# A feed-forward block computed transposed, and attention weights transposed by VectorE and DMAs instead of TensorE

**Profile.** The page is one execution under the profiler, slowest core; times in us unless marked ns, Lnnn a source line. Parts: engine busy times, 40 slices in busy tenths (PEclk is TensorE's granted clock), DMA queues, the critical chain, the costliest instruction groups (busy, mean ns, idle before and its releaser), DMA issues. The chain is left out here.

```text
span 3365.5 us, 161808 instructions
## 1 busy us (share of the span) xinstructions
PE 3244.6 (96%) x64406; PEld 2382.4 (71%) x64406; DVE 2574.7 (77%) x3610; ACT 2387.6 (71%) x4352; POOL 2484.7 (74%) x2081
## 2 busy tenths in 40 slices
PE   5589999999999999999999999999999999999996
PEld 4247777777777777777777777777777777777775
DVE  5268787787878778787787878778787877878784
ACT  2257777777777777777777777777777777777774
POOL 2567777777777777777777777777777777777773
PEclk8789999999999999999999999999999999999998
DMA  5022222232222232222222222222222222222221
GB/s 143 27 64 64 62 62 58 59 91 61 65 62 59 58 84 68 62 65 60 59 76 76 60 62 65 58 78 74 59 63 62 62 70 82 58 59 64 63 60 50
DMA packets 156366, 221.85 MB, mean 66 GB/s; under 512 B 31099, under 2 KB 56841, under 8 KB 156325
## 3 DMA queue, kind: packets, MB, share of 16 engines
q1 hardware_dynamic: 156324, 221.31, 24.6%
HBM read 28.20 MB, written 4.24 MB: 10 GB/s over the span
## 5 line engine op out<-in xcount | busy, mean ns | idle before, releaser
L487 POOL TENSOR_TENSOR rsum<-rsum,rn 128x1024 f32<-128x1024 f32 x384 | 726.7, 1903 | 415.5 <-DVE rn L948 415.4
L479 POOL TENSOR_TENSOR rsum<-prod 128x512 f32<-128x512 f32 x768 | 971.8, 1276 | 40.1 <-DVE prod L925 28.3
L925 DVE TENSOR_TENSOR prod<-gp,tables 128x1024 f32<-128x1024 f32 x768 | 920.0, 1218 | 58.1 <-ACT sq L655 44.5
L1207 PE MATMUL gp<-wqkv,yT 128*128 128x512 f32 x1536 | 800.2, 603 | 1.5 <-DVE prod L925 0.9
L655 ACT ACTIVATE sq<-gp 128x512 f32<-128x512 f32 x768 | 459.6, 598 | 171.0 <-PE gp L1207 146.4
L493 POOL TENSOR_TENSOR pr<-pr,pinv 128x1024 f32<-128x1024 f32 x192 | 365.2, 1902 | 211.4 <-DVE pinv L971 211.4
L663 ACT ACTIVATE qT<-tp 128x512 f32<-128x512 f32 x384 | 229.3, 597 | 394.3 <-PE tp L1217 394.0
L1217 PEld LDWEIGHTS tp<-ident,rsum 128*128 128x128 f32 x3072 | 368.6, 142 | 163.0 <-ACT qT L663 63.6
L932 DVE TENSOR_REDUCE n<-sq 128x16 f32<-128x1024 f32 x384 | 457.2, 1211 | 23.6 <-ACT sq L655 23.6
L1217 PE MATMUL tp<-ident,rsum 128*128 128x128 f32 x3072 | 468.9, 276 | 5.4 <-POOL rsum L487 4.0
L1262 PEld LDWEIGHTS zp<-wo,oT 128*128 128x128 f32 x3072 | 375.3, 193 | 92.4 <-issue 91.7
(11 more groups left out here) (234 smaller groups left out, 4826.6 us busy)
## 6 DMA issues: line engine op xcount, KB each, us to landing
vw<-v SPq DMA_DIRECT2D x1152, 128.0 KB, 2.3
vw<-v SPq DMA_DIRECT2D x576, 64.0 KB, 2.0
wqkv<-in_L_ffn_Wqkv SPq DMA_DIRECT2D x24, 256.0 KB, 3.6
wqkv<-in_L_ffn_Wqkv SPq DMA_DIRECT2D x6, 512.0 KB, 4.4
wo<-in_L_ffn_Wo SPq DMA_DIRECT2D x24, 128.0 KB, 2.9
x<-in_L_attn_x SPq DMA_DIRECT2D x4, 512.0 KB, 8.0
out<-x SPq DMA_DIRECT2D x4, 512.0 KB, 4.5
vw<-in_L_ffn_W SPq DMA_DIRECT2D x1, 2046.0 KB
```

Of the source, the lines that this page charges most:

```text
L479: nc.gpsimd.tensor_tensor(rsum[:, c].rearrange("p (h x d) -> p h x d", x=2, d=DH // 2), straight, crossed[:, :, ::-1, :], ALU.add).then_in ...
L487: nc.gpsimd.tensor_tensor(both, both, rn[:, 2 * i * HPC:(2 * i + 2) * HPC, None].to_broadcast([P, 2 * HPC, DH]), ALU.mult).then_inc(rot_do ...
L925: nc.vector.tensor_tensor(prod[:, c % 2].rearrange("p (w h d) -> p w h d", w=2, d=DH), G[c % 2][:, None, :].to_broadcast([P, 2, CH]).rearr ...
L1207: last = mm(G[c % 2], yT[:, s, 0:P], wqkv[:, CHUNK_COL[c]:CHUNK_COL[c] + CH], start=True, stop=True)
```

**Old kernel.**

- median of 3 runs (lowest, highest): 3366.18 us (3363.25, 3371.04)
- profiled execution: time, span: 3367.3 us, 3365.5 us
- busy: TensorE (PE): 3244.6 us, 96%
- busy: VectorE (DVE): 2574.7 us, 77%
- busy: ScalarE (ACT): 2387.6 us, 71%
- busy: GpSimd (POOL): 2484.7 us, 74%
- GpSimd's gating product `hm` (341 elements), one: 911 ns
- VectorE's passes over 1024 elements, one: 1209 to 1225 ns
- DMA, share of its 16 engines: 24.6%

**Reference program.**

```python
def attn_layer(x, Wqkv, qs, ksc, Wo):          # x is shift_tokens(x)
    q, k, v = split(x @ Wqkv)                   # 16 heads of 64
    q = rotary(l2norm(q) * qs); k = rotary(l2norm(k) * ksc)
    return local_attention(q, k, v) @ Wo        # softmax over 64 keys for each of 32 queries
def ffn_layer(x, g, bln, W1, b1, W2, b2):       # x is shift_tokens(x)
    xn = (x - mean) / sqrt(var + 1e-05) * g + bln
    a, gate = split(xn @ W1 + b1)               # 341 each
    return a * gelu(gate) @ W2 + b2
for i in range(6):
    x = attn_layer(shift_tokens(x), ...) + x
    x = ffn_layer(shift_tokens(x), ...) + x
```

**Patch.**

- P: VectorE transposes the normalised P in blocks of 32 by 32 (`p_turn`), and eight DMAs for each tile move the blocks to where the product with the values reads them (`p_move`); before, TensorE transposed and ScalarE copied. The value windows are placed by 4 or 5 DMAs a tile instead of 8 or 10.
- Feed-forward: a DMA shifts the tokens in SBUF; VectorE sums, GpSimd centres, ScalarE squares, GpSimd scales. The result is transposed once, and the up projection has W1's columns on partitions. GELU adds its bias as it reads PSUM, and one VectorE operation adds the other bias and multiplies. There is no centring product and no transpose of the hidden rows.
- Newton's step for the l2 norms moves from VectorE to GpSimd, as four operations.
- The feed-forward block runs three frames behind instead of two, and the order of work in each engine's frame is rewritten. The setup no longer folds the centring into W1, and all biases are made in one go.

```diff
@@ sync
+            def p_move(q, s):
+                sp.wait_ge(pv_done, q * 2 + (s + CR))
+                sp.sem_inc(pw_free, 1)
+                sp.wait_ge(tr_done, q * 2 + (s + 1 + CR))
+                for w in range(WINS):
+                    for half in range(2):
+                        low = w // 2 * BAND + half * WIN
+                        sp.dma_start(pw[low:low + WIN, w % 2], pT[w * WIN:(w + 1) * WIN, half]).then_inc(pw_in, 16)
+            def ffn_shift(q):
+                sp.wait_ge(x_upd, q * 2 + (2 + CR))
+                sp.dma_start(xy[1:P, :, 1, :], xy[0:P - 1, :, 2, :]).then_inc(f_sh, 16)
+                sp.dma_start(xy[0:1, 1, 1, :], xy[P - 1:P, 0, 2, :]).then_inc(f_sh, 16)
@@ gpsimd
+            def newton(q, s):
+                tile = q * 2 + s
+                pool.wait_ge(y0_done, tile + (1 + CR))
+                nc.gpsimd.tensor_tensor(nt[:], z0[:], z0[:], ALU.mult).then_inc(na_done, 1)
...
+                nc.gpsimd.tensor_tensor(rn[:], nt[:], z0[:], ALU.mult).then_inc(rn_done, 1)
+            def ffn_centre(q):
+                pool.wait_ge(f_su, q + (1 + CR))
+                nc.gpsimd.tensor_tensor(nmf[:], suf[:], neg_inv[:, 0:1].to_broadcast([P, TPB]), ALU.mult).then_inc(f_nm, 1)
...
+                nc.gpsimd.tensor_tensor(yn[:], yf, nmf[:, :, None].to_broadcast([P, TPB, D]), ALU.add).then_inc(f_ce, 1)
+            def ffn_normalise(q):
...
+                nc.gpsimd.tensor_tensor(yn[:], yn[:], rsf[:, :, None].to_broadcast([P, TPB, D]), ALU.mult).then_inc(f_yn, 1)
-            def ffn_gated(q, s):
...
-                nc.gpsimd.tensor_tensor(hm[:, s], ha[:, s], gg[:, s], ALU.mult).then_inc(f_hm, 1)
@@ scalar
-            def pt_copy(q, s):
...
-            def ffn_h_copy(q, s):
...
+            def ffn_gelu(q, L):
...
+                for c, (_, size) in enumerate(FCH):
...
+                    last = nc.scalar.activation(ggT[0:size, c, :], src, ACT.Gelu, bias=b1T[0:size, at_tile(L), 3 + c:4 + c].rearrange("p l c -> p (l c)"))
@@ vector
+            def p_turn(q, s):
+                dve.wait_ge(norm_done, q * 2 + (s + 1 + CR))
+                dve.wait_ge(pw_in, (q * 2 + s) * MOVES + CR)
+                nc.vector.transpose(pT[:].rearrange("p k (h j) -> p h k j", j=WIN), pr[:, s].rearrange("p c (a k j) -> p (c a) k j", a=2, j=WIN)).then_inc(tr_done, 1)
+            def ffn_sums(q):
...
+                nc.vector.tensor_reduce(suf[:], yf, AX.X, ALU.add).then_inc(f_su, 1)
+            def ffn_gated(q, c, L):
+                size = FCH[c][1]
+                src = PO[1][:, c * S:(c + 1) * S] if c < 2 else T[0:size, S:2 * S]
+                return nc.vector.scalar_tensor_tensor(out=hmT[0:size, c, :], in0=src, scalar=b1T[0:size, at_tile(L), c:c + 1].rearrange("p l c -> p (l c)"),
+                                                      in1=ggT[0:size, c, :], op0=ALU.add, op1=ALU.mult)
@@ tensor
-            def p_turn(q, s):
...
-            def ffn_centred(q):
...
-            def ffn_h_turn(q, s):
...
+            def ffn_up(to, first, c):
+                at, size = FCH[c]
+                return mm(to[0:size], w1c[:, first + at:first + at + size], ynT[:], start=True, stop=True, skip_group_check=True)
```

More of the change, by code:

```diff
@@ L32 @@
 KQ = 4
-AHEAD = 2
+AHEAD = 4
 LOADED = 3
-WO_LOADS = 64
+WO_LOADS = 16
 MASKED = -1.0e25
@@ L176, in build @@
         wmod_in = sem("wmod_in")
-        w1_out, b1_out = ([sem(f"{n}{i}") for i in range(2)] for n in ("w1_out", "b1_out"))
+        w1_out = [sem(f"w1_out{i}") for i in range(2)]
         wq_in = [sem(f"wq_in{k}") for k in range(KQ)]
@@ L250, in _ @@
         def _(sp):
-            for s in vw_in:
+            for s in vw_in + [pw_in, f_sh]:
                 sp.sem_inc(s, CR)
@@ L334, in layer_loads @@
[L334 to L343, removed]
-                    bands(q, 0)
[L345 to L367, removed]
+                for w in range(1, WINS):
+                    low = w // 2 * BAND
+                    sp.dma_start(vw[low:low + BAND, s, w % 2], v[(w - 1) * WIN:(w + 1) * WIN, s]).then_inc(vw_in[s], 16)
+                sp.dma_start(vw[WIN:BAND, s, 0], v[0:WIN, s]).then_inc(vw_in[s], 16)
@@ new lines, in next_wo, with next_w1, next_w2, begins @@
+            def next_wo(q):
+                sp.wait_ge(wo_done, q * 2 + CR)
+                load_wo(q // B)
+            def next_w1(q):
+                sp.wait_ge(f_gw, q + CR)
+                load_w1(q // B)
+            def next_w2(q):
+                sp.wait_ge(f_z, q * 2 + CR)
+                load_w2(q // B)
+            def begins(p):
+                return isinstance(p, int) and 0 < p < DEPTH * B and p % B == 0
+            def frame(q):
+                ahead, new, one, two = (has(q + 1), has(q), has(q - 1), has(q - 2))
+                if one:
+                    bands(q - 1, 1)
+                    p_move(q - 1, 0)
+                if two:
+                    if begins(q - 2):
+                        next_w1(q - 2)
+                if one:
+                    if begins(q - 1):
+                        next_wo(q - 1)
+                if two:
+                    ffn_shift(q - 2)
+                if ahead:
+                    if begins(q + 1):
+                        next_qk(q + 1, 0)
+                        next_qk(q + 1, 1)
+                if new:
+                    bands(q, 0)
+                if ahead:
+                    if begins(q + 1):
+                        next_qk(q + 1, 2)
+                        next_qk(q + 1, 3)
+                        next_v(q + 1)
+                if one:
+                    p_move(q - 1, 1)
+                if two:
+                    if begins(q - 2):
+                        next_w2(q - 2)
@@ L375, in _ @@
                 sp.wait_ge(w1_out[i], 16 * DEPTH // 2)
-                sp.wait_ge(b1_out[i], 16 * DEPTH // 2)
             sp.wait_ge(zeroed, 2)
+            load_w1(0)
+            load_wo(0)
+            load_w2(0)
+            q = -1
             for L in range(DEPTH):
[L379 to L382, removed]
+                loop = max(L * B + 3, 2)
+                end = (L + 1) * B - 1
+                for f in range(q, loop):
+                    frame(f)
+                with sp.Fori(loop, end) as f:
+                    frame(f)
+                q = end
+            for f in range(q, DEPTH * B + 2):
+                frame(f)
             for i in range(4):
@@ L505, in ffn_residual @@
                 pool.wait_ge(f_fin, q * 2 + FR)
-                nc.gpsimd.tensor_tensor(xb[:], xf[:], b2all[:, at_tile(layer_of(q)), :].to_broadcast([P, TPB, D]), ALU.add).then_inc(f_xb, 1)
-            def ffn_gated(q, s):
-                pool.wait_ge(f_gelu, q + (1 + CR))
-                pool.wait_ge(f_hab, q * 2 + (s + 1 + CR))
-                pool.wait_ge(f_hT, q * 2 + (s - 1 + CR))
-                nc.gpsimd.tensor_tensor(hm[:, s], ha[:, s], gg[:, s], ALU.mult).then_inc(f_hm, 1)
+                nc.gpsimd.tensor_tensor(xb[:].rearrange("p t (a d) -> p t a d", a=2), xf, b2all[:, at_tile(layer_of(q)), :].rearrange("p l (a d) -> p l a d", a=2).to_broadcast([P, TPB, 2, D // 2]), ALU.add).then_inc(f_xb, 1)
             def frame(q):
-                ahead, new, one, two = (has(q + 1), has(q), has(q - 1), has(q - 2))
+                ahead, new, one, two, three = (has(q + 1), has(q), has(q - 1), has(q - 2), has(q - 3))
                 if one:
+                    newton(q - 1, 0)
+                    rotary_sum(q - 1, 0, 2)
+                    rotary_sum(q - 1, 0, 3)
+                    rotate(q - 1, 0, 0)
+                    rotate(q - 1, 0, 1)
+                if new:
+                    load_x(q, 1)
+                if two:
+                    normalise(q - 2, 1)
+                if one:
+                    rotary_sum(q - 1, 1, 0)
+                    rotary_sum(q - 1, 1, 1)
+                    rotary_sum(q - 1, 1, 2)
                     rotary_sum(q - 1, 1, 3)
+                    newton(q - 1, 1)
                     rotate(q - 1, 1, 0)
+                if three:
+                    ffn_centre(q - 3)
+                if one:
                     rotate(q - 1, 1, 1)
@@ L645, in _ @@
                     s_key_copy(g + 2)
-                if g == GROUPS - 2:
-                    s_weights(1)
-            for L in range(2, DEPTH):
-                s_weights(L)
+            s_bias()
             def square(q, s, c):
@@ L724, in ffn_gelu @@
                 nc.scalar.preload_act_table_set("natural_log_exp_and_others")
-            def ffn_h_copy(q, s):
-                act.wait_ge(f_hT, q * 2 + (s + 1 + CR))
-                act.wait_ge(f_z, q * 2 + (s - 1 + CR))
-                nc.scalar.activation(hT[:, s, :], T[:, 0:3 * P], ACT.Copy).then_inc(f_hTc, 1)
             def frame(q):
-                ahead, new, one, two = (has(q + 1), has(q), has(q - 1), has(q - 2))
+                new, one, two, three = (has(q), has(q - 1), has(q - 2), has(q - 3))
@@ new lines, in frame @@
+                if one:
+                    square(q - 1, 1, 0)
```

(232 more changed lines are left out.)

507 lines of the change are left out of this document (152 added, 355 removed).

**Outcome.** Slower: a run takes 0.86% more time than it did.

The changed kernel took 3396.23 us (median of 4 runs, 3394.23 to 3398.75) against 3366.66 us for the kernel before (4 runs): ratio 1.0086, 95% interval 1.007 to 1.0102. It is slower by 0.9%, where 3100 us was forecast.

A forecast was written before the change was run, and what follows sets the result against it. TensorE, busy for all of the steady 300 us, was taken to set the pace. Four fifths of a net 317 us, 255 us, came off 3366 us, setup and deeper pipeline about cancelling; stated as 3100 us, range 3025 to 3210.

The forecast's parts named there:

- 255 us were forecast: TensorE over the whole kernel: about four fifths of a net 317 us less work, counted as 255 us saved.
- work taken off it shortens the frame until another engine fills it: TensorE in the steady part: it sets a frame's pace, so less work there shortens the frame; 33.3 to some 30.6 us.
- 365.9 us of busy time: TensorE: transposes of P (199.1 us), of gated hidden rows (101.4 us) and the centring product (65.4 us) go.
- 49 us more: Up projection on TensorE: 1152 records of 256 columns at an estimated 305 ns, 351 us, 49 us more than before.
- the 15 us of the setup: Setup before the layers: loses its serial weight folding, perhaps 15 us; a pipeline one frame deeper costs about as much.
- The rival that was named: GpSimd's Newton steps wait for ScalarE's guess, rotations come later; frame 1.5 us longer, about 3500 us; slower by over 0.2%: 0.07.
- GpSimd's load: GpSimd per frame: grows from 24.6 to about 26.5 us and fits the shorter frame with little slack.
- VectorE was to stay level: VectorE per frame: bias operations and Newton steps go, transposes of P and gating come; about level at 25 us.

**Why the prediction was wrong.**

- **The main cause: the work taken off TensorE was real, and its time came back as waits in the same frame.** A frame is the work on one batch element of one layer; there are 96. Read from the start of one piece to the start of the next, TensorE has 2.83 us less to do in a frame, 272 us over 96 frames; 255 us were forecast. But the frame went from 32.65 to 32.77 us. The trace shows 1.98 us of waits at four places where there were none; from 240 to 3300 us they add up to 69.0, 39.9, 36.6 and 35.9 us. The other 1.0 us (32.77 - (32.65 - 2.83) - 1.98) is inside the busy time: pieces beside a wait take longer (a group of four transposes between two waits 0.66 us instead of 0.44, a chunk, that is 512 columns of the queries, keys or values, 0.96 us after a wait instead of 0.86), and short holds hide under modelled ends. They were not added up piece by piece. The step that failed is "work taken off it shortens the frame until another engine fills it". No engine filled: VectorE was busy for 252.86 and GpSimd for 243.77 of 300 us. A frame is a loop of handovers between in-order engines, and the loop became the limit first.
- **One of the waits is shown by itself.** The up projection was moved into the PSUM banks of the product of P and the values, so that this product waits for ScalarE's table load (1.28 us), GELU and VectorE's gating of another batch element, 0.76 us a frame. With GELU replaced by a function of the loaded table the kernel took 3323.49 us instead of 3396.23, and 72.7 us / 96 = 0.76 us. The same replacement in the kernel before changed nothing (3366.93 us, ratio 0.9992). The Trainium skill ("ScalarE: Activation LUTs", What ACT_TABLE_LOAD costs) gives about 1283 ns for a load; the trace agrees, with 1283 ns for the mean of 96. The page adds a drain of about 1380 ns for each switch; the trace shows none behind the load, as GELU starts 0.02 us after it ends (1626.50 + 1.28 = 1627.78, and 1627.80), and none ahead of it, as ScalarE's operation before it ends at 1626.48.
- **The other three waits are one knot, at the boundary between two elements.** In the old order an element's first chunk and the next one into the same bank started 5.32 us apart (1601.32 and 1606.64), and the time between was filled: a transpose of hidden rows, a chunk, the down projection, a product with the values and a group of transposes. That gave ScalarE and VectorE time to square the first chunk and to multiply it, after which the bank is free. In the new order only one chunk and one group of transposes (0.86 + 0.44 us) stand there, against a round trip of 2.32 us from the end of the first chunk to the start of the next in its bank (1609.41 to 1611.73). Several chains end there within half a microsecond. Taking seven eighths of VectorE's transposes out changed nothing (3397.8 us), taking the Newton step out changed nothing (3398.65 us), and both together with the table loads (3323.47 us) gave no more than the loads alone. Only when ScalarE's copy of the values out of PSUM was also put ahead of its guess of the norms, and the first product halved, did the time fall further, to 3273.46 us, with TensorE busy for 294.96 of 300 us. So 123 us of the 272 came back by edits that leave TensorE's instructions alone. These edits also leave work of the other engines out, the last two were not measured apart, and what holds the rest stays open.
- **The size of the saving came out near by luck in part.** The removed transposes and the centring product were counted at 365.9 us of busy time, but hold TensorE for 3.00 us a frame, 288 us; the up projection was to cost 49 us more and costs 0.17 us a frame, 16 us. Counting four fifths of the net 317 us made up for both. The sum (3366 - 255, with the 15 us of the setup and those of the deeper pipeline cancelling) gives 3111 us and not the 3100 stated, and the steady frame before was 32.65 us, not 33.3; neither matters beside a saving that did not come.
- **The rival that was named did not hold.** It was that GpSimd's Newton steps hold up the rotations and, with the DMAs for P in the chain, make a frame 1.5 us longer. GpSimd's four Newton operations do come in order behind ScalarE's guess and take 0.24 to 0.25 us each, as estimated; but without the step the kernel is as slow (3398.65 us), and TensorE waits for the DMAs that move P for 3.8 us in the whole run. GpSimd's load, forecast at 26.5 us a frame, is 243.77/300 x 32.77 = 26.6.
- **VectorE was to stay level; it rose** from 238.15 to 252.86 us in 300. The transposes took 1.23 us, as estimated. What was missed is the lower bound on the norms (`n2g`), 619 ns instead of 224, twice a frame, and the sums of 0.39 us. What `n2g` costs the kernel is open: with seven eighths of the transposes left out, the chain to the waiting chunk ran through it (0.72 us, then the guess of the norms and the copy of the values), and no run gave it its old form back.
- **Start and fill were mis-sized.** The setup was to lose about 15 us and the pipeline, one frame deeper, to cost as much. The layers start 7.7 us earlier, but from there the first tile takes 126.4 us instead of 93.9 to come through: 32.5 us, a whole frame. The net 24.8 us is most of the measured loss of 29.6 us; with frames as long as before there was nothing to pay it back.

**What to carry to other kernels.**

An engine that is busy all the time sets the pace only as long as its order of work hides every handover; before counting work off it as time, look at what the removed pieces stood between, and at which PSUM banks the rest now shares. Work of the busy engine between a matmul and the next one into the same bank must be at least as long as that bank's way through the other engines (here 2.32 us). When cutting the last releaser of a wait brings nothing, another chain ends just behind it: cut them together before judging either, and count a deeper pipeline as one more frame of fill.

**What was not expected of the hardware.**

The lower bound on the norms works on 128 x 32 elements and took 224 ns in the kernel before, as an operation on one tile in SBUF and a constant. Written with a second tile in SBUF it took 619 ns on average. VectorE and GpSimd in order of time, changed kernel:

```profile
1605.78 0.72 DVE L953 TENSOR_TENSOR n2g<-n,tiny 128x32 f32<-128x32 f32 x1
```

```profile
1603.83 2.62 POOL L516 TENSOR_TENSOR rsum<-prod 128x512 f32<-128x512 f32 x2 [0.69 <-PE tp L1218]
```

It ends at 1606.50, just as GpSimd's operation does (1606.45). The other one of the frame ends at 1618.83, and GpSimd's operation beside it at 1618.78. So it is with 191 of the 192: they start while GpSimd works and end 0.05 to 0.11 us after its operation. Once GpSimd was idle (from 172.86 to 175.58), and there the same form took 0.19 us:

```profile
174.70 0.19 DVE L953 TENSOR_TENSOR n2g<-n,tiny 128x32 f32<-128x32 f32 x1
```

The Trainium skill ("SBUF — State Buffer", SBUF: two separate sides) says that VectorE and GpSimd share a pair of ports as an exclusive lock, which a VectorE operation with two SBUF inputs also needs while GpSimd reads SBUF, and that the loser waits for the whole instruction. The trace agrees, by these ends and by the 0.19 us. What the longer operation costs the kernel is not shown, as no run puts the old form back.
